# Two attention layers on eight cores: the first pair's h rows placed in four portions, one ahead of the w rows

## What was changed

The h rows of the first pair are placed one variant at a time, with a semaphore for each. Each variant takes 4 transfers of 16 KB for each part, 32 transfers in all, where there were 8 of 64 KB. Only variant 0 is placed ahead of pair 0's w rows; the variants 1 to 3 follow, and then pair 1's w rows. The wait for pair 0's rows that the sync engine had between the two is gone. TensorE waits for each variant when it comes to it; VectorE waits for all four before it writes the second buffer.

```diff
-        self.h_first = sem("h_first")
+        self.h_first = [sem(f"h_first{v}") for v in range(VARIANTS)]
...
-def place_first_h(eng, t, S, part):
-    rows = t.q[0][MAIN + KROWS * part:MAIN + KROWS * (part + 1)].rearrange("p v e n -> p (v e) n").bitcast(F32)
-    for b in range(2):
-        for g in range(COLBLOCKS):
-            eng.dma_start(rows[:, :, bass.ts(2 * g + b, GRID // 2)], t.h_parts[part][b::2, 0, bass.ts(g, GRID // 2)].bitcast(F32)
-                          ).then_inc(S.h_first, 16)
+def place_first_h(eng, t, S, part, v):
+    for e in range(2):
+        row = t.q[0][MAIN + KROWS * part:MAIN + KROWS * (part + 1), v, e].rearrange("p (g b n) -> p g b n", g=COLBLOCKS, b=2)
+        for b in range(2):
+            lines = t.h_parts[part][4 * v + 2 * e + b::4 * VARIANTS, 0].rearrange("p (g n) -> p g n", g=COLBLOCKS)
+            eng.dma_start(row[:, :, b].bitcast(F32), lines.bitcast(F32)).then_inc(S.h_first[v], 16)
...
     sp.wait_ge(S.rel_hi, TABLE_UNITS)
-    place_first_h(sp, t, S, 0)
+    place_first_h(sp, t, S, 0, 0)
     sp.wait_ge(S.rel_lo, TABLE_UNITS)
-    place_first_h(sp, t, S, 1)
+    place_first_h(sp, t, S, 1, 0)
     sp.wait_ge(S.rel_hi, REL_UNITS)
     place_w(0, 0)
-    sp.wait_ge(S.rows[0], 16 * rows_loads(0))
+    for v in range(1, VARIANTS):
+        for part in range(2):
+            place_first_h(sp, t, S, part, v)
     place_w(1, 1)
-    sp.wait_ge(S.h_first, 16 * 8)
+    for v in range(VARIANTS):
+        sp.wait_ge(S.h_first[v], H_FIRST)
     sp.wait_ge(S.h_stored, 64)
     place_h(1, 1)
```

More of the change, by code:

```diff
@@ L103, in h_loads @@
     return 2 * ((p + 1) // 2)
+H_FIRST = 16 * 2 * 2 * 2
 def output_rows(p, n):
@@ L610, in pair_ready @@
         if p == 0:
-            pe.wait_ge(S.h_first, 16 * 8)
+            pe.wait_ge(S.h_first[0], H_FIRST)
         else:
@@ L626, in tensor_layer @@
             pe.wait_ge(S.spread, (VARIANTS - 1) * (p + 1))
-            for v in range(1, VARIANTS if p else 1):
-                pe.wait_ge(S.h_rows[p % 2][v], 16 * h_loads(p))
+            for v in range(1, VARIANTS):
+                if p:
+                    pe.wait_ge(S.h_rows[p % 2][v], 16 * h_loads(p))
+                else:
+                    pe.wait_ge(S.h_first[v], H_FIRST)
             for u in range(2 * KTILES):
@@ L671, in ahead @@
                 pe.wait_ge(S.spread, (VARIANTS - 1) * p + s // COLBLOCKS)
+                v = s // COLBLOCKS
                 if p:
-                    pe.wait_ge(S.h_rows[p % 2][s // COLBLOCKS], 16 * h_loads(p))
+                    pe.wait_ge(S.h_rows[p % 2][v], 16 * h_loads(p))
+                else:
+                    pe.wait_ge(S.h_first[v], H_FIRST)
             if m >= S_RING:
@@ L875, in spread @@
         if p == 1:
-            dve.wait_ge(S.h_first, 16 * 8)
+            for v in range(VARIANTS):
+                dve.wait_ge(S.h_first[v], H_FIRST)
             dve.wait_ge(S.h_stored, 64)
```

## The program it belongs to

```python
def attention(x):                                   # N = 1024 tokens, per head
    q, k, v = heads(x @ qkv_w + qkv_b)
    attn = q * SCALE @ k.T                          # (N, N)
    rel_h = einsum('bhwc,hkc->bhwk', q, Rh)         # 32 rows of keys per query
    rel_w = einsum('bhwc,wkc->bhwk', q, Rw)         # 32 columns of keys per query
    attn = attn + rel_h[..., :, None] + rel_w[..., None, :]
    return concat(softmax(attn) @ v) @ proj_w + proj_b
x = x + attention0(group_norm(x))
x = x + attention1(group_norm(x))
```

## Baseline

| what | us |
|---|---|
| time, median of 3 runs | 349.47 (348.68 to 349.62) |
| the profiled execution's own time | 349.95 |
| its span, slowest core | 348.2 |
| spans of the 8 cores | 339.1 to 348.2 |
| TensorE busy | 316.3 (91%) |
| ScalarE busy | 239.0 (69%) |
| VectorE busy | 217.5 (62%) |
| chain that ended last: TensorE / DMA | 79% / 7% of the span |
| mean granted clock of the slowest core | 0.885 |

### Profiler output for the unedited kernel

How to read it: one execution, slowest core, us unless ns; L and a number is a source line. 1 busy time by engine, 2 the same in 40 slices (tenths; PEclk the granted TensorE clock), 3 DMA queues, 4 the chain that set the end, 5 groups by cost and what they waited for, 6 DMA issues and landing times.

```text
span 348.2 us, 4355 instructions; the slowest of 8 cores (339.1 to 348.2 us)
## 1 busy us (share of the span) xinstructions
PE 316.3 (91%) x1627; PEld 172.0 (49%) x1627; DVE 217.5 (62%) x299; ACT 239.0 (69%) x285; POOL 42.1 (12%) x46
## 2 busy tenths in 40 slices
PE   2799997999999999999799998599999999999980
PEld 1478985444443333334578897333333444333440
DVE  2859634428496949693954963541949494966470
ACT  1257544899699999996134854379999999999520
POOL 6624103040320000000002510300000000000000
PEclk9998555999999999999957955599999999999985
DMA  6207885597495979300000698565878788820021
GB/s 186 51 0 112 185 134 94 186 169 121 73 114 94 115 97 113 45 2 0 1 3 0 96 183 150 91 190 83 112 102 107 104 105 112 104 40 0 2 68 30
DMA packets 14268, 31.11 MB, mean 89 GB/s; under 512 B 3320, under 2 KB 5176, under 8 KB 14240
## 3 DMA queue, kind: packets, MB, share of 16 engines
q1 hardware_dynamic: 12416, 24.68, 48.0%
q0 software_dynamic: 1712, 6.01, 5.5%
q10 hardware_dynamic: 112, 0.07, 0.1%
HBM read 7.94 MB, written 6.03 MB: 40 GB/s over the span
## 4 chain that ended last, share of the span: by engine, by line
PE 79%; DMA 7%; DVE 6%; SPq 2%; ACT 2%; issue 2%; ACTq 0%
PE scores L591 32%; PE acc L602 27%; PE scores L537 6%; DMA q<-split 5%; PE scores L579 4%; PE scores L503 3%; DMA qk_bias<-in_L_qk_bias 2%; DVE inverses L898 2%; PE acc L579 2%; DVE late L908 2%; PE acc L547 2%; PE scores L618 1%; SPq L416 1%; ACT probs_ring L763 1%; DVE sums L896 1%
## 5 line engine op out<-in xcount | busy, mean ns | idle before, releaser
L763 ACT ACTIVATE probs_ring<-scores 128x1024 f32<-128x1024 f32 x192 | 185.9, 1022 | 33.8 <-PE scores L591 33.8
L591 PE MATMUL scores<-q,k 128*128 128x512 f32 x384 | 117.5, 430 | 7.8 <-DMA q<-split 7.8
L591 PEld LDWEIGHTS scores<-q,k 128*128 128x128 f32 x384 | 66.8, 193 | 95.0 <-issue 41.6
L602 PE MATMUL acc<-probs_ring,v 128*32 128x512 f32 x768 | 103.3, 610 | 1.2 <-ACT probs_ring L763 1.2
L881 DVE CAST q<-q 112x2048 fp32r<-112x2048 f32 x36 | 42.7, 1242 | 25.2 <-DMA q<-split 16.0
L898 DVE RECIPROCAL inverses<-sums 128x512 f32<-128x512 f32 (+1 forms) x14 | 40.6, 2897 | 0.5
L908 DVE TENSOR_TENSOR late<-acc,inverses 32x512 f32<-32x512 f32 (+3 forms) x56 | 34.2, 611 | 1.8
L896 DVE LOAD_MASK_SELECT sums<-acc x28 | 0.3, 9 | 55.6 <-PE acc L602 55.6
L602 PEld LDWEIGHTS acc<-probs_ring,v 128*32 128x32 f32 x768 | 15.2, 108 | 37.9 <-issue 32.4
L485 POOL CAST q_parts<-q_parts 32x1024 fp32r<-32x1024 f32 x12 | 12.4, 1034 | 101.1 <-ACT q_parts L725 100.2
L579 PE MATMUL scores<-q_parts,tables 96*128 96x192 f32 x96 | 20.7, 387 | 1.6 <-issue 1.6
(11 more groups left out here) (85 smaller groups left out, 203.6 us busy)
## 6 DMA issues: line engine op xcount, KB each, us to landing
q<-split SPq DMA_DIRECT2D x24, 256.0 KB, 5.7
scratch_h<-q POOLq DMA_DIRECT2D x8, 640.0 KB, 7.1
q<-scratch_h SPq DMA_DIRECT2D x80, 64.0 KB
k<-late SPq DMA_DIRECT2D x36, 128.0 KB, 8.0
q<-q_parts SPq DMA_DIRECT2D x12, 256.0 KB, 7.1
q<-q_parts SPq DMA_DIRECT2D x12, 128.0 KB, 7.4
q<-q SPq DMA_DIRECT2D x16, 64.0 KB
x<-in_x SPq DMA_DIRECT2D x4, 192.0 KB, 4.6
```

What stands on the lines that cost most here:

```text
L591: last = nc.tensor.matmul(dst[:, half(n)], t.k[p % 2][:, e, bass.ts(KEY_TILES[s], 128)], t.q[p % 2][:, KEY_TILES[s] % VARIANTS, e, half(n) ...
L602: last = nc.tensor.matmul(t.acc[p % 2][VW * m:VW * (m + 1), :], t.v[:, p, KEY_TILES[s], HD * e:HD * e + VW], probs[:, e, half(n)], start=( ...
L763: nc.scalar.activation(t.probs[n % P_RING][:, e, :], score_buffer(t, m)[:], ACT.Exp, bias=-SHIFT).then_inc(S.exp_done, 1)
```

## Timing with the edit

New time over old: 1.0474, so slower.

The changed kernel takes 365.22 us (median of 4 runs, 364.07 to 368.7), against 349.48 us before: a ratio of 1.0474, with a 95% interval of 1.0377 to 1.057. It is 15.7 us slower. A ratio is that of the mean times, and an execution in which the cores of one die ran at a lower clock than the others is left out of the ratios and of the medians. The profiled execution took 366.24 us; its slowest core, core 5, has a span of 363.1 us, and all eight cores lie between 353.0 and 363.1 us.

What follows compares the result with a forecast made beforehand. The prediction took TensorE's wait for a transfer as the bound where the change acts. Saving 5.2 us and charging 0.9 us left 4.3 us: 349.5 - 4.3 = 345.2 us, range 342.8 to 349.2.

Steps and rivals of the forecast that it cites:

- The saving in TensorE's idle time ahead of each score stage: Before each layer's first scores: 3.3 us saved in the second layer, 1.95 us in the first, capped by idle time.
- A landing of the first pair's w rows in 5.9 us: Second layer, issue to landing: about 5.9 us instead of about 9.2 us, without three quarters of h moved alongside.
- The cost of issuing one small transfer: Behind the first pair's w rows: 24 smaller issues at about 0.6 us each, 14.4 us added.
- a near tie: Second layer: next pair's w rows should land near 236 to 237 us, second pair's scores due at about 237.
- the charge of 0.9 us: Over both layers: 0.9 us lost to the next pair's near tie and the store of h overlapping these transfers.
- The strongest way to the other side: Small transfers at 0.9 us apiece, some 4 us late per layer: 5.2 saved, 8 lost, about 352 us; slower had chance 0.10.
- the 5.2 us of start saving: Ahead of the scores in both layers: 3.3 us plus 1.95 us of TensorE idle time saved, summed to 5.2 us.

## Looking back

### Why the prediction was wrong

The forecast was 345.2 us, in a range of 342.8 to 349.2; the kernel took 365.22 us, against 349.48 us before, so it moved the other way. The main cause of the slowdown: the 24 small transfers of variants 1 to 3 take 17.2 to 17.3 us to issue, and the w rows of the second head pair, issued only behind them, come late. In the last 6 us of that issue in the first layer the DMA engines are nearly idle (13% busy, where they were full before), and the traffic held back then meets the loads of the third pair and of the second layer's weights. All eight cores then wait for those weights, 6.7 us in the mean. With those w rows moved ahead of the small transfers, and nothing else changed, the kernel took 347.86 us, 0.9945 of the kernel before; with the w rows held back in the kernel before, without any small transfer, it took 376.35 us, 1.0756 of it; and with the second layer's weights loaded earlier in the changed kernel it took 355.71 us.

Below, a score stage is the stretch from a layer's first score matmul to the layer's end, as a mean over the eight cores of the profiled execution.

Point by point:

- The saving in TensorE's idle time ahead of each score stage was forecast about right. A landing of the first pair's w rows in 5.9 us was expected, and the spread copies that wait for them began 5.9 us after the issue in both layers (45.62 to 51.47 us, 223.94 to 229.82 us). TensorE's idle time before the first scores fell from 5.83 to 2.20 us in the second layer, where 3.3 us were expected, and vanished in the first, where 1.95 us were. The stretch from the start of the second layer to its scores shrank by 1.4 us only, as all eight cores entered that layer at a granted clock of 0.50, where four had entered it at 1.00 before; the forecast had no term for that.
- The cost of issuing one small transfer was slightly too low: 17.3 / 24 = 0.72 us where 0.6 us was taken.
- The next pair's rows in the second layer were called a near tie with the scores that need them, landing 24 to 25 us after the first w issue. The w rows did so: issued at 241.93 and landed by 248.34, which is 25.0 us after 223.30. The h rows behind them came later, and TensorE waited 2.15 us for them (2.6 us in the mean over the cores), alone more than the 0.9 us charged for everything.
- The step that failed is the charge of 0.9 us, over both layers, for all that the 24 small transfers delay. It followed the delay as far as the second pair and stopped. The queue had not caught up by then: the third pair's loads were issued straight behind, when the scores of the first pair were done, and its keys took a median of 15.5 us to land instead of 8.2 us (all `k<-late` between 225 and 285 us, and between 217 and 275 us before). In the first layer GpSimd issues the next weights after the second pair's spread copies, so that chain was delayed by the same rows (73.70 us on core 5, against 69.12 us on core 0 before) and its loads met the same backlog. The term measured 11.7 us in the first layer and 5.6 us in the second, 17.3 us in place of 0.9.
- The strongest way to the other side named the right direction and too short a path. It had an issue cost 0.9 us, which made the last variant and the next pair's rows some 4 us late in each layer, and gave 352 us. An issue cost 0.72 us and no variant of the first pair was waited for longer than 0.6 us. The next pair's rows were waited for by 0.8 us in the first layer and 2.6 us in the second, means over the cores; most of the 17.3 us came behind them, with the third pair's rows and the weights.
- TensorE's clock was left out of the sum. On the slowest core the granted clock was 0.98 up to the wait for the weights, in which TensorE idled 6.05 us, and 0.50 for the next 16.5 us, in which it was busy 16.21 us; 0.50 is 1.2 GHz, the lower of its two levels. A step with its adapter products then took 5.4 us (93.15 to 98.54 us), against 2.9 to 3.0 us for the same step before. The section "HAM oscillation — how this bites in real kernels" of the Trainium skill's page "TensorE: Matmul & The Clock Gate" tells of kernels whose waits for DMA let the clock fall in this manner; the trace agrees in the fall after such a wait. With the weights issued earlier the whole first-layer loss shrank from 11.7 to 1.3 us. Wait and clock were not tried apart. As an estimate, of the mean of 11.7 us the traces show 6.7 us of waiting for the weights and 0.8 us for h rows, and most of the other 4.2 us would be the clock; on the slowest core, 6.05 us of waiting and half of the 16.21 busy us at 0.50 make 14.2 us, and its stage was 14.5 us longer than on the same core before.

The kernel with the w rows moved ahead returned less than the 5.2 us of start saving promised: 347.86 us against 350.05 us for the kernel before on the same chip. It saves 2.0 and 2.4 us ahead of the two score stages and gives back 1.5 and 1.9 us inside them. Of the 1.9 us in the second layer, 1.2 us is a wait before the first step that needs variant 1, whose small transfers now stand behind four w issues. Most of the 1.5 us in the first layer is two cores, one of which waits 7.4 us for h rows of its fourth to sixth pair; why those came late there is not shown.

### What to carry to other kernels

Splitting a transfer so that its first piece arrives early costs issue time on the queue for every piece, and that time is paid by whatever stands behind: compute the issue time of all pieces and move the next large transfer ahead of those that aren't urgent. Then follow a delayed transfer until the queue has caught up with where it was before, not only to its first reader: here the longest wait was for a 9 KB load, issued by another engine 22 us after the first scores and waited for 30 us after them. A transfer that looks free since its reader comes late may be filling time in which the DMA engines have nothing else to do.

### What the runs showed of the hardware

- A 16 KB transfer between partitions of SBUF costs the sync engine no less issue time than one of 256 KB: 0.72 us a piece over the 24, 0.6 us for one of the w rows. From 57.5 to 63.5 us in the first layer, where little else was in flight, pieces of 16 KB kept the DMA engines 13% busy and moved 40 GB/s.
- The section "Issuing engines are not separate DMA queues" of the Trainium skill's page "DMA: Bandwidth & Descriptors" says that transfers started by different engines run interleaved on the same 16 DMA engines. The trace agrees: GpSimd's 9 KB load landed after 14.1 us behind the sync engine's backlog, after 5.1 us in the kernel before, and after 6.0 us when it was issued ahead of the backlog. The same section calls the time to initiate a transfer usually small beside the transfer; for these 16 KB pieces it was the limit, and the measurement decides.
- Half clock can outlast the wait that brought it: 16.5 us at 0.50 on the slowest core of the changed kernel, with TensorE busy nearly all the time. Cores differ in it. On core 0 of the same execution the mean from 90 to 106 us was 0.81, and that core's span was 355.8 us against 363.1 us.
